# Attention weighing with queries as rows, and a weight-sum ring for each engine, in a quantised transformer layer

### What does this kernel compute?

```python
xn = layernorm(x)                                     # x: 2 x 4096 x 2048
q = xn @ w_dq.T @ w_uq.T                              # 2048 -> 1536 -> 2048
k, v = split(xn @ w_dkv.T @ w_ukv.T)                  # 2048 -> 512 -> 2 x 2048
attn = softmax(causal(q_h @ k_h.T / sqrt(128)))       # each of 16 heads
a = concat(attn @ v_h) @ w_out.T

def wq(w): s = clip(mean(abs(w)), 1e-5); return clip(round(w / s), -1, 1) * s
def aq(x): s = 127 / clip(max(abs(x), -1), 1e-5); return clip(round(x * s), -128, 127) / s
h = silu(aq(xn) @ wq(w_gate).T) * (aq(xn) @ wq(w_up).T)   # 2048 -> 8192
y = x + a + aq(h) @ wq(w_down).T
```

### What does the change do?

Weighing takes the exponentials of 128 queries as the weights of TensorE and 129 columns as the moving side: the 128 values of a key tile and a column of ones. The result has queries as rows, so the sums stand in a column beside the output. DVE divides straight out of PSUM, TensorE transposes the eight blocks of a head, and DVE copies them out, as one more item between the fills. Values are made for one head at a time. Items use two PSUM banks in turn, and scores three. Queries of the three key slots that differ between the cores are copied apart once a head, so that the score product has a fixed address; weighing has the output address by register.

The 192 blocks are divided anew: 6 summed by ACT during the token stage, 8 after it, 82 by DVE (ring of four, issued by SP) and 35 by ACT (ring of two, issued by Pool) in the attention, and 61 instead of 35 in the gate and up stage. h goes out and in again in pairs of blocks (8 KB a row), the quantised tokens are kept by tile, and the compress weights come in four chunks, each after a token tile. At the start DVE and TensorE wait for the identity alone, the last output tile is done in halves, and several waits stand later or earlier.

```diff
-NU, NA, NG = 12, 145, 35
...
+NF, NU, NV, NS = 6, 8, 82, 35
+NG = 3 * FH - NF - NU - NV - NS
...
+V_RING, S_RING = 4, 2
+V_AFTER = (1, 2, 4, 5, 7, 9, 11, 13, 14, 16, 17)
+S_AFTER = (3, 9, 15, 22, 29)
...
     def sync_prog(e):
-        e.dma_start(out=xr[:, 0, :], in_=xk_d[0:128, :]).then_inc(x_in[0], 16)
-        e.dma_start(out=identb[:], in_=ident_d).then_inc(c_in, 16)
-        for it in range(1, 4):
+        e.dma_start(out=identb[:], in_=ident_d).then_inc(c_id, 16)
+        for it in range(4):
             e.dma_start(out=xr[:, it, :], in_=xk_d[it * 128:(it + 1) * 128, :]).then_inc(x_in[it], 16)
...
+        for b in range(NV):
+            if b >= V_RING:
+                e.wait_ge(p_v, 2 * (b - V_RING + 1))
+            e.dma_start(out=svr[:, b % V_RING, :], in_=scale_blocks[V_FIRST + b]).then_inc(v_in[b % V_RING], 16)
...
     def pool_prog(e):
...
+        for b in range(NS):
+            if b >= S_RING:
+                e.wait_ge(p_s, 2 * (b - S_RING + 1))
+            e.dma_start(out=ssr[:, b % S_RING, :], in_=scale_blocks[S_FIRST + b]).then_inc(s_in[b % S_RING], 16)
...
     def act_prog(e):
...
         def abs_half(i):
-            k, half = S_BLOCKS[i // 2], i % 2
-            e.wait_ge(p_in[k % 4], 16 * (k // 4 + 1))
-            buf = sring[:, k % 4, 1024 * half:1024 * half + 1024]
-            a = e.activation(out=buf, in_=buf, func=AF.Abs, accum_out=acc_col(k, half))
-            if half == 1:
-                a.then_inc(p_s, 1)
...
+            b, half = divmod(i, 2)
+            e.wait_ge(s_in[b % S_RING], 16 * (b // S_RING + 1))
+            buf = ssr[:, b % S_RING, 1024 * half:1024 * half + 1024]
+            e.activation(out=buf, in_=buf, func=AF.Abs, accum_out=acc_col(S_FIRST + b, half)).then_inc(p_s, 1)
...
-                if h >= 1 and t == 1:
-                    log_sums(h - 1)
-                if h >= 1 and t == 5:
-                    inv_sums(h - 1)
-                if t >= 8 and t % 4 == 0 and pk < 2 * len(S_BLOCKS):
+                if t in S_AFTER and pk < 2 * NS:
                     abs_half(pk)
                     pk += 1
...
     def dve_prog(e):
-        e.wait_ge(c_in, 16 * 4)
+        e.wait_ge(c_id, 16)
...
+        def normalise(h):
             e.wait_ge(pv_mm, NKC * (h + 1))
             if h >= 1:
...
+                e.wait_ge(kv_mm, ITEM_NO["o", h - 1, 0])
+                e.wait_ge(nr_v, 3 * h)
+            cols = (rcp[:, 0:3], rcp[:, 3:5], rcp[:, 5:8])
+            for g in range(3):
+                e.reciprocal(out=cols[g].unsqueeze(2), in_=sums_out[g][:, :, 128:129]).then_inc(rc_v, 1)
+            for g in range(3):
+                e.wait_ge(rc_v, 3 * h + g + 1)
+                e.tensor_tensor(out=onrm_out[g], in0=sums_out[g][:, :, 0:128],
+                                in1=cols[g].unsqueeze(2).to_broadcast([128, 2 if g == 1 else 3, 128]), op=ALU.mult
+                                ).then_inc(nr_v, 1)
...
         for h in range(HN):
-            fl = fills_of(h)
             if h >= 1:
-                raw_copy(h - 1)
-            for i, f in enumerate(fl):
-                fill_evac(f, banks[7])
-                if i == 2 and h >= 1:
-                    normalise(h - 1)
+                normalise(h - 1)
+            for i, f in enumerate(items_of(h)):
+                item_evac(f, 6 + ITEM_NO[f] % 2)
                 if i == 4:
                     q_copy(h + 1)
-                if 2 <= i <= 15 and pk < 2 * len(V_BLOCKS):
+                if i in V_AFTER and pk < 2 * NV:
                     abs_half(pk)
                     pk += 1
...
     def pe_prog(e):
-        e.wait_ge(c_in, 16 * 4)
+        e.wait_ge(c_id, 16)
...
+                        for cc in range(KVCD):
+                            mm = e.matmul(out=bank[:, 128 * u:128 * u + 128],
+                                          lhsT=ckv[:, cc, (4 * j + u) * 128:(4 * j + u + 1) * 128],
+                                          rhs=wukv[:, cc, D + i * 128:D + (i + 1) * 128],
+                                          start=(cc == 0), stop=(cc == 3))
...
-            e.matmul(out=pp[1][:, cols], lhsT=onesb[:], rhs=ptile[:, n % 4, q0:512], start=first, stop=last,
-                     skip_group_check=True)
-            e.matmul(out=pp[0][:, cols], lhsT=vg[:, (h // 2) % 2, key, (h % 2) * 128:(h % 2) * 128 + 128],
-                     rhs=ptile[:, n % 4, q0:512], start=first, stop=last, skip_group_check=True).then_inc(pv_mm, 1)
+            for b in range(key % 4 if key < 8 else 0, 4):
+                mm = e.matmul(out=out_block(key, b), lhsT=ptile[:, n % 4, 128 * b:128 * b + 128],
+                              rhs=vg[:, h % 2, key, 0:129], start=(t == 0 and b in (0, 3)) or (t == 1 and b == 0),
+                              stop=(t == NKC - 1), skip_group_check=True)
+            mm.then_inc(pv_mm, 1)
...
-                if n + 2 < NKC * HN:
-                    score(n + 2)
...
+                if n + 3 < NKC * HN:
+                    score(n + 3)
+                if t == 0:
+                    todo = [(i, 0, 4) for i in range(min(2, len(items)))]
+                else:
+                    i = t // 2 + 2 - (t % 2 == 0)
+                    todo = [(i, 0, 2) if t % 2 else (i, 2, 4)] if i < len(items) else []
+                for i, lo, hi in todo:
+                    f = items[i]
+                    if lo == 0:
+                        e.wait_ge(kv_ev, ITEM_NO[f] - 2)
+                    fill_mm(f, 6 + ITEM_NO[f] % 2, lo, hi)
                 weigh(n)
```

More of the change, by code:

```diff
@@ L39, with items_of @@
 TILES = [0, 4, 1, 5, 2, 6, 3, 7] + list(range(8, NKC))
[L42 to L54, removed]
-NU, NA, NG = 12, 145, 35
[L57 to L62, removed]
+def items_of(h):
+    fl = [f for j in range(9) for f in (("k", h + 1, j), ("v", h + 1, j))] if h + 1 < HN else []
+    return fl[:3] + [("o", h - 1, 0)] + fl[3:] if h >= 1 else fl
+FIRST_ITEMS = [f for j in range(9) for f in (("k", 0, j), ("v", 0, j))]
+ALL_ITEMS = FIRST_ITEMS + [f for h in range(HN) for f in items_of(h)] + [("o", HN - 1, 0)]
+ITEM_NO = {f: i + 1 for i, f in enumerate(ALL_ITEMS)}
+NITEM = len(ALL_ITEMS)
+LAST_FILL = ITEM_NO["v", HN - 1, 8]
+NF, NU, NV, NS = 6, 8, 82, 35
+NG = 3 * FH - NF - NU - NV - NS
+V_FIRST, S_FIRST, G_FIRST = NF + NU, NF + NU + NV, NF + NU + NV + NS
+V_RING, S_RING = 4, 2
+V_AFTER = (1, 2, 4, 5, 7, 9, 11, 13, 14, 16, 17)
+S_AFTER = (3, 9, 15, 22, 29)
 def build_nc():
@@ L174, in sem @@
         return stack.enter_context(nc.semaphore(name))
-    c_in, c_set = sem("c_in"), sem("c_set")
+    c_id, c_in, c_set = sem("c_id"), sem("c_in"), sem("c_set")
     x_in = tuple(sem("x_in%d" % i) for i in range(4))
-    wk_in, wr_in, wu_c = sem("wk_in"), tuple(sem("wr_in%d" % i) for i in range(4)), sem("wu_c")
+    wk_in, wr_in, wu_c = tuple(sem("wk_in%d" % i) for i in range(4)), tuple(sem("wr_in%d" % i) for i in range(4)), sem("wu_c")
     bq_v, bn_v, ll_s, ls_s, nb_v, xn_s = (sem("bq_v"), sem("bn_v"), sem("ll_s"), sem("ls_s"),
@@ L199, in build_nc @@
     hs_o = (sem("hs_o0"), sem("hs_o1"))
-    hb_in = tuple(sem("hb_in%d" % i) for i in range(4))
+    hb_in = (sem("hb_in0"), sem("hb_in1"))
     hx_t, hx_v, dg_v, row_mm, row_v = sem("hx_t"), sem("hx_v"), sem("dg_v"), sem("row_mm"), sem("row_v")
@@ L205, in build_nc @@
     xo_in, ao_in = (sem("xo_in0"), sem("xo_in1")), (sem("ao_in0"), sem("ao_in1"))
-    y_o = tuple(sem("y_o%d" % i) for i in range(4))
+    y_o, y_l = tuple(sem("y_o%d" % i) for i in range(4)), sem("y_l")
     scale_blocks = [w[k] for w in (wg_d, wu_d, wd_d) for k in range(FH)]
@@ L237, in sync_prog @@
             e.dma_start(out=xo[:, it % 2, :], in_=xk_d[it * 128:(it + 1) * 128, :]).then_inc(xo_ld[it % 2], 16)
-        e.wait_ge(kv_ev, NFILL)
-        e.dma_start(out=xqfm[:], in_=xqs_d.rearrange("f p c -> p f c")).then_inc(xqf_in, 16)
+        e.wait_ge(qp_mm, 2 * QCD)
+        for k in range(NU):
+            e.wait_ge(qp_mm, 2 * (QCD + 2 * k))
+            if k >= 4:
+                e.wait_ge(p_u, k - 3)
+            e.dma_start(out=sring[:, k % 4, :], in_=scale_blocks[NF + k]).then_inc(p_in[k % 4], 16)
+        e.wait_ge(p_u, NU)
+        for b in range(NV):
+            if b >= V_RING:
+                e.wait_ge(p_v, 2 * (b - V_RING + 1))
+            e.dma_start(out=svr[:, b % V_RING, :], in_=scale_blocks[V_FIRST + b]).then_inc(v_in[b % V_RING], 16)
+        e.wait_ge(kv_ev, LAST_FILL)
+        e.wait_ge(xqs_o[0], 64)
+        e.wait_ge(xqs_o[1], 64)
+        e.dma_start(out=xqfm.ap().rearrange("p t f c -> p t (f c)"), in_=xqs_d.rearrange("t p c -> p t c")
+                    ).then_inc(xqf_in, 16)
         for n in range(FH):
@@ L265, in load_wd @@
             e.dma_start(out=dst[:, m % 2, :], in_=wd_d[m]).then_inc(d_in[m % 2], 16)
-        for n in range(8):
-            load_h(n)
-        e.wait_ge(u_mm, FH)
+        for p in range(9):
+            load_h(p)
         load_wd(0)
         load_wd(1)
-        for n in range(8, 32):
-            load_h(n)
+        for p in range(9, 16):
+            load_h(p)
```

(149 more changed lines are left out.)

291 lines of the change are left out of this document (153 added, 138 removed).

### Where does the old version spend its time?

The page is one execution under the profiler, slowest core; times in us unless marked ns, Lnnn a source line. Parts: engine busy times, 40 slices in busy tenths (PEclk is TensorE's granted clock), DMA queues, the critical chain, the costliest instruction groups (busy, mean ns, idle before and its releaser), DMA issues.

```text
span 2761.5 us, 36665 instructions; the slowest of 8 cores (2750.2 to 2761.5 us)
## 1 busy us (share of the span) xinstructions
PE 2481.5 (90%) x12316; PEld 1178.3 (43%) x12316; DVE 1277.2 (46%) x1565; ACT 1174.9 (43%) x1372; POOL 191.0 (7%) x352
## 2 busy tenths in 40 slices
PE   2998998777777777789999999999999988999997
PEld 1554444333333333344444444444444433444443
DVE  4874335455555555553444444444444544442221
ACT  2663123545454454555554545433333125532220
POOL 0000210000010001000000000000000010000000
PEclk9999999999898989899999999999999999999999
DMA  8668793545454455528887777655553497895551
GB/s 212 232 185 197 165 261 129 192 163 219 183 222 175 185 196 191 222 77 256 307 295 267 267 267 267 238 191 191 191 191 130 128 272 258 290 302 216 198 202 61
DMA packets 99568, 579.19 MB, mean 210 GB/s; under 512 B 11330, under 2 KB 11330, under 8 KB 44098
## 3 DMA queue, kind: packets, MB, share of 16 engines
q0 software_dynamic: 49088, 278.94, 31.1%
q1 hardware_dynamic: 50306, 297.92, 30.5%
HBM read 553.75 MB, written 50.33 MB: 219 GB/s over the span
## 4 chain that ended last, share of the span: by engine, by line
PE 72%; DMA 13%; DVE 6%; issue 5%; ACT 2%; ACTq 0%; DVEq 0%; SPq 0%; POOL 0%; POOLq 0%
PE pp L989 31%; PE pp L1045 12%; PE pp L833 5%; PE pp L861 4%; PE pp L1035 4%; DMA sring<-wut 4%; PE pp L886 4%; DMA sring<-wgt 3%; PE pp L1000 3%; PE pp L934 3%; PE pp L936 2%; DVE accTw L568 2%; PE pp L880 2%; DMA sring<-wdt 2%; PE pp L919 2%
## 5 line engine op out<-in xcount | busy, mean ns | idle before, releaser
L989 PE MATMUL pp<-xqfm,tw 128*128 128x512 bf16 x4096 | 884.4, 379 | 1.2 <-DVE gs L682 1.2
L989 PEld LDWEIGHTS pp<-xqfm,tw 128*128 128x128 bf16 x4096 | 400.7, 98 | 484.7 <-issue 1.6
L435 ACT ACTIVATE ptile<-pp 128x512 bf16<-128x512 f32 (+3 forms) x576 | 312.0, 559 | 252.0 <-PE pp L919 140.4
L934 PE MATMUL pp<-ptile,onesb 128*128 128x512 bf16 (+3 forms) x576 | 225.5, 391 | 153.7 <-ACT ptile L435 145.3
L568 DVE TENSOR_REDUCE accTw<-sring 128x1 f32<-128x1024 f32 x194 | 234.6, 1209 | 0.0
L689 DVE TENSOR_TENSOR hst<-pp,gs 128x1024 f32<-128x1024 f32 x64 | 78.4, 1225 | 333.9 <-PE pp L989 323.5
L579 DVE CAST vg<-pp 128x512 bf16<-128x512 f32 x144 | 99.5, 691 | 283.2 <-PE pp L886 282.6
L936 PE MATMUL pp<-ptile,vg 128*128 128x512 bf16 (+3 forms) x576 | 225.8, 392 | 0.0
L886 PE MATMUL pp<-wukv,ckv 128*128 128x256 bf16 x1152 | 194.9, 302 | 5.9 <-DVE kg L577 5.6
L880 PE MATMUL pp<-ckv,wukv 128*128 128x512 bf16 x576 | 168.7, 378 | 20.7 <-DVE vg L579 18.9
L919 PE MATMUL pp<-qcur,kg 128*128 128x512 bf16 (+1 forms) x448 | 183.8, 410 | 0.1
(11 more groups left out here) (150 smaller groups left out, 2727.1 us busy)
## 6 DMA issues: line engine op xcount, KB each, us to landing
sring<-wgt POOLq DMA_DIRECT2D x64, 1024.0 KB, 7.3
sring<-wut POOLq DMA_DIRECT2D x64, 1024.0 KB, 6.8
gst<-wgt SPq DMA_DIRECT2D x64, 1024.0 KB, 7.3
ust<-wut SPq DMA_DIRECT2D x64, 1024.0 KB, 9.0
dst<-wdt SPq DMA_DIRECT2D x64, 1024.0 KB, 5.7
xr<-xk SPq DMA_DIRECT2D x36, 1024.0 KB, 5.5
sgb<-wdt POOLq DMA_DIRECT2D x35, 1024.0 KB, 10.1
hs<-hst POOLq DMA_DIRECT2D x64, 512.0 KB, 6.6
```

The costliest lines, as they stand in the source:

```text
L435: e.activation(out=ptile[:, n % 4, q0:512], in_=banks[4 + n % 3][:, q0:512], func=AF.Exp, scale=SCALE, bias=EXPB).then_inc(ex_s, 1)
L934: e.matmul(out=pp[1][:, cols], lhsT=onesb[:], rhs=ptile[:, n % 4, q0:512], start=first, stop=last, skip_group_check=True)
L989: mm = e.matmul(out=banks[b0 + half], lhsT=tw[:, n % 3, gu, fc, :], rhs=xqfm[:, fc, half * 512:(half + 1) * 512], start=(fc == 0), stop=(f ...
```

### What were the times without the change?

| | |
|---|---|
| time, median of 3 runs (lowest to highest) | 2765.51 us (2761.04 to 3127.19) |
| the profiled execution, its own time / span of its slowest core | 2763.08 / 2761.5 us |
| TensorE (PE) busy | 2481.5 us, 90% of the span |
| DVE / ACT busy | 1277.2 / 1174.9 us |
| tokens, to their last compress product; queries; first fills | 5 to 217 us; to 407 us; to 429 us |
| attention, 429 to 1285 us; one head, from one copy of its output (889.90) to the next (947.07) | 856 us; 57.2 us |
| gate and up products (4,096 matmuls) | 884.4 us |
| one DVE copy of keys or values out of PSUM | 0.69 us |
| granted clock (share of full) and PE busy, 760 to 900 us | 0.90; 108.51 of 140 us |
| the same, 1350 to 2000 us (gate and up) | 1.00; 650 of 650 us |

### What was predicted before the run?

It took TensorE (31 us), DVE (about 30) and ACT (about 27) as near-evenly loaded, 38 us a head; savings of 257 in attention plus 12, 10, 6 and 8 sum to 293, giving 2,470 us, range 2,405 to 2,560.

### Did it help?

The kernel now needs 12.2% less time.

The kernel takes 2426.86 us (median of 6 runs, 2422.74 to 2820.65) against 2764.38 us of the kernel before in the same series: a ratio of 0.8784 (95% interval 0.876 to 0.8809). Some executions of both kernels took 10 to 16% longer, the new kernel's with the cores of one die at a granted clock of 0.82; the ratios here, and the two times of the last experiment, leave such executions out.

A forecast was written before the change was run, and what follows sets the result against it.

The forecast's parts named there:

- the stalls behind the weight-sum ring: Attention, 429 to 1285 us: in one 57.2 us head, 29.8% of the chain of waits is loads of the shared ring.
- a shorter weighing: Attention: 128 queries by 129 columns replace two 512-column products; weighing needs about 7.5 us of TensorE a head.
- the token and query stages: Before the attention: 12 us net saved at the start as a 30 us table load is no longer awaited, 10 in queries.
- The ring for each engine: Attention: each engine gets its own ring and loads, and blocks summed there fall from 145 to 117; no separate size given.
- The size of the gain in the attention: Attention: 15 heads at 38 us and 29 for the last, 599 us instead of 856, 257 saved.
- That loss of 7 us: Attention: TensorE 31, DVE about 30, ACT about 27 us a head will not overlap fully, so 38 us a head.
- The price of the short products: Attention: 128-column products with a weight load each take 56 ns apiece, read from 16 transposes.
- The feared 150 ns: Rival: short matmuls cost 150 ns, not 56; 4,500 add 420 us, about 2,790 us in all; chance of slower 0.02.
- First fills: First keys and values, before the attention heads: 6 us saved.
- from the gate products to the end: End of the up stage and the last output: 8 us saved.
- the gate products: Gate and up stage: 884 us at full matmul rate, stays unchanged.

The follow-up runs named there:

- the last experiment: The kernel before with all 145 attention blocks in its one ring, spread evenly over a head and loaded in order of use: 2597.87 and 2601.25 us.

### Why was the prediction right, and where its steps failed?

The prediction forecast 2,470 us (2,405 to 2,560), and 2426.86 was measured. It put the gain in the attention, as it is, and took it from the stalls behind the weight-sum ring and from a shorter weighing. That the total came so near is partly luck: the attention gave 80 us more than forecast, and the token and query stages together 35 us less.

**The main cause.** The attention lost 337 of its 854 us, a head going from 57 to 32.5 us, in two parts that the runs separate. First, the waits for weight blocks. One of them in the kernel before (chain of waits: start, duration, what): a half sum of DVE ends, Pool issues the next load, ACT sums what has landed, and only then comes the exponential on which TensorE's weighing waits.

```profile
904.56 1.22 DVE accTw L568
...
905.80 0.02 POOLq L314
...
906.32 5.97 DMA sring<-wut
...
913.34 0.19 ACT sring L411
913.52 0.49 ACT ptile L435
...
914.35 0.58 PE pp L934
```

Over the heads, 429 to 1224 us, TensorE's wait for the exponentials was (us in total, times, longest):

```profile
PE pp L934 <- ACT ptile L435: 145.1, 41, 5.9
```

ACT itself waited 190.2 us for blocks of the shared ring, and the granted clock was 0.90. With the same 145 blocks in the same ring, only spread evenly over the head and loaded in the order of use, the kernel before took 2,598 to 2,601 us, 169 less: over 14 heads TensorE was idle 101 us less, and its products took 59.5 us less with the granted clock at 0.98 instead of 0.90. With 28 blocks fewer as well, at nearly the new kernel's places, it took 2565.85 us, another 30 less or so, and TensorE's wait for exponentials fell to 0.8 us. That is some 199 us. The new weighing with the old places and order was not run. Second, the products and the banks: from there to the new kernel a head goes from 42.7 to 32.5 us. Of these 10 us about 7 are the weighing: 132 products of 57 ns are 7.5 us, where two products for each key tile took some 14 (30 tiles of 512 columns, at 0.22 us, and two of each shorter size). Most of the rest fits the waits that ended: in the kernel before with spread blocks, 28 of them fewer, TensorE waited 47 us over its heads, about 3 each, for DVE's copies out of PSUM, in the new one 11 us over all heads. This second split is worked out from rows, not run apart.

**The ring for each engine was the wrong cure to credit.** The prediction said that the change frees the heads by giving DVE and ACT their own rings, and by cutting the blocks summed there from 145 to 117. With the 117 blocks back in one shared ring, loaded in the order of use, the new kernel took 2431.57 us, the same as with two. In the kernel before, two rings, with ACT's half sums moved into pairs, gave 2632.36 us, a gain of 132 us where spreading gave 169 with one ring; with a single slot of its own ACT still waited 91.5 us for its blocks. What the runs show to count is where the half sums stand in a head and the order of the loads, taken together. The cut of 28 blocks, with the places a little different, came to some 30 us in the kernel before.

**The size of the gain in the attention.** The prediction summed TensorE's work to 31 us a head, DVE's to 30 and ACT's to 27, and took 38 us since three such engines would not overlap. That loss of 7 us was assumed from no row. Measured were 32.5 us a head, with TensorE busy for 450.07 of 456 us at the full clock; the 5.5 us too many in each of 15 heads, some 80 us, are nearly all of the miss in the attention (337 measured, 257 forecast). Part of what lets the engines overlap is shown by the new kernel with one PSUM bank instead of two for the keys and values that TensorE makes: 45.8 us a head, 198 us more in all, TensorE waiting 77 and 61 us for DVE's copies. The second bank is there because a result with queries as rows, and its sums as a column, fits in three banks instead of four; the prediction did not price it.

**The price of the short products.** 56 ns for a product of 128 columns with its own weight load, read off the transposes of the token stage, held for weighing and values: 0.23 us for four, 0.45 for eight. The feared 150 ns did not come. The price named for them, about 2,790 us in all, does not follow as it stands: 420 us on top of 2,470 make 2,890, unless the 7 us a head set aside for lost overlap (105 us) take up a part.

**The token and query stages.** Forecast: 12 and 10 us less, the first from a start that no longer waits for a table load of 30 us, with loads and sums of six more weight blocks allowed for. Measured on the slowest core: 9 and 4 us more. The statistics do begin 25 us earlier, at 11.78 us, but the second token tile lands only at 37 us, and later tiles take 9 to 13 us where the stage was bound by TensorE before (busy 153.95 of 155 us). Leaving the six new sums out of that stage brings 11 us back, to 215 us, and the whole to 2416.58 in one execution. Some 10 of the forecast 12 are missing without them too on the slowest core, about 5 on the mean of the eight; the loads of query weights that now fall into the stage are only suspected. The stage has also become uneven: its end, at 216.0 to 217.7 us on the eight cores before, now lies between 212.0 and 226.2, and the cores that are first and last there finish at 2399.4 and 2422.8 us. In the query stage TensorE waits 14.9 us for its weights (3.4 before), with loads of 18 and 21 us in the chain; why they took so long was not tried.

**The rest.** First fills 6 us less, as forecast; from the gate products to the end 8.6 us less, forecast 8; the gate products the same 884.4 us.

### What carries over to other kernels?

A side stream through a small ring can hold back the main one though no engine and no queue is full: before splitting the ring, look whether its uses are bunched and whether its loads are in the order of use; moving and reordering them gave 169 us here with nothing added. With the side waits gone, TensorE ran 98.7% of the time next to two engines at 74 and 85%, with two banks for what DVE copies out, and at 76% with one (475.45 of 622 us). So here the longest engine was the right price of a well-buffered stage; a discount for lost overlap should come from a row that shows a single buffer. An earlier start is worth only as much as the data that it needs can arrive earlier.

### What was unexpected of the hardware?

Four products in five of the new heads are of 128 or 129 columns with a weight load of 98 ns each by the records, and TensorE still runs at 56 to 57 ns a product, with the weight loads 72% of the time in flight (329.24 of 456 us) and the clock at 1.00. In the heads of the kernel before, with 78% of the time busy, the granted clock was 0.90, so the 41 waits of up to 5.9 us for exponentials cost twice: as idle time, and in products that ran slower behind them, a 512-column one in 0.43 us instead of 0.22. With one bank for the keys and values, by contrast, TensorE was busy for 76% of the time with no wait above 1.4 us, and the clock stayed at 1.00.
